# Expert stage: row numbers and expert numbers read in fewer, larger groups of registers

## The diff under test

SyncE reads its row numbers in four groups, of five blocks each, where it had five groups, of 2, 3, 5, 5 and 5 blocks. TensorE reads twelve expert numbers before the first block and eight after `hidden` of block 10, where it read four before the first block and four after `hidden` of blocks 0, 4, 8 and 12.

```diff
-            STARTS, AHEAD = [0, 2, 5, 10, 15, SURE], 1
+            STARTS, AHEAD = [0, 5, 10, 15, SURE], 1
...
             block_expert = {}
+            FIRST_EXPERTS = 12
 
             def load_experts(k, last):
-
-                n = min(4, last - k)
+                n = last - k
                 if n > 0:
...
-            load_experts(0, SURE)
+            load_experts(0, FIRST_EXPERTS)
             keep_busy(BUSY_BEFORE_BLOCKS, bankA[0], ident_h, ch[:, 0:384])
...
                     hidden(k)
-                    if k % 4 == 0:
-                        load_experts(k + 4, k1)
+                    if k == FIRST_EXPERTS - 2:
+                        load_experts(FIRST_EXPERTS, SURE)
                     if k > k0:
                         down(k - 1)
```

## The program it belongs to

```python
x = x + jnp.tanh(g_xattn[0]) * _L0_xattn_ref(_layernorm(x, axis=-1), ctx_1024, ctx_1024, ...)
x = x + jnp.tanh(g_ffn[0]) * _L0_ffn_ref(_layernorm(x, axis=-1), ...)

def _L0_ffn_ref(x, gate_w, gate_b, w1, b1, w2, b2):
    xf = x.reshape(-1, d)                       # 2048 tokens of 128
    logits = xf @ gate_w.T + gate_b
    top1 = jnp.argmax(logits, axis=-1)
    out = jnp.zeros_like(xf)
    for e in range(n_experts):                  # 8 experts, hidden size 512
        h = jax.nn.relu(xf @ w1[e].T + b1[e])
        y = h @ w2[e].T + b2[e]
        out = out + jnp.where((top1 == e)[:, None], y, jnp.zeros((), y.dtype))
    return out.reshape(b, s, d)
```

## Baseline

| | before |
|---|---|
| time, median of 3 runs | 188.9 us (186.54 to 191.26) |
| the profiled execution's own time | 189.89 us |
| its span | 188.1 us |
| TensorE matmul busy | 156.8 us (83%) |
| VectorE, ScalarE, GpSimd busy | 105.2, 84.6, 90.9 us |
| chain of waits, share of TensorE | 51% |
| chain of waits, share of SyncE's queue | 13% |
| its line L265 (register reads) | 5% |
| its lines L343 and L335 (issues of weights and rows) | 4% and 3% |

### Profiler output for the unedited kernel

The page is one execution under the profiler, slowest core; times in us unless marked ns, Lnnn a source line. Parts: engine busy times, 40 slices in busy tenths (PEclk is TensorE's granted clock), DMA queues, the critical chain, the costliest instruction groups (busy, mean ns, idle before and its releaser), DMA issues.

```text
span 188.1 us, 6597 instructions
## 1 busy us (share of the span) xinstructions
PE 156.8 (83%) x2505; PEld 123.6 (66%) x2505; DVE 105.2 (56%) x265; ACT 84.6 (45%) x201; POOL 90.9 (48%) x164
## 2 busy tenths in 40 slices
PE   7789869959799999999998799880799698899940
PEld 2255547637588878888786676550388698898930
DVE  0996857837478787879884415471034254534420
ACT  3269657636366656665665152300134343533400
POOL 8949800000004761688156882415007376767660
PEclk9999999999999999999999657997569999999995
DMA  3985555899100000101010111017574958677210
GB/s 124 275 312 191 197 194 197 263 360 374 57 5 3 3 3 3 60 4 60 4 61 2 63 57 58 32 57 261 198 254 163 316 185 259 223 209 261 99 42 14
DMA packets 17840, 25.89 MB, mean 138 GB/s; under 512 B 2367, under 2 KB 11201, under 8 KB 17809
## 3 DMA queue, kind: packets, MB, share of 16 engines
q1 hardware_dynamic: 16016, 21.71, 34.7%
q0 software_dynamic: 1504, 3.49, 5.2%
q10 hardware_dynamic: 288, 0.27, 0.4%
HBM read 10.23 MB, written 4.69 MB: 79 GB/s over the span
## 4 chain that ended last, share of the span: by engine, by line
PE 51%; SPq 13%; issue 10%; DMA 7%; DVE 7%; POOL 5%; ACT 3%; POOLq 1%; ACTq 0%; DVEq 0%
PE bankU L1094 16%; PE bankA L1010 5%; SPq L265 5%; SPq L343 4%; PE bankX L1117 4%; SPq L335 3%; DMA qk_st<-sorted_rows 3%; PE bankX L1122 3%; PE bankX L1127 3%; POOL out L498 2%; PE bankC L978 2%; DMA x_sb<-in_x 2%; PE bankC L1015 2%; PE bankC L988 2%; PE bankC L1020 2%
## 5 line engine op out<-in xcount | busy, mean ns | idle before, releaser
L747 DVE TENSOR_REDUCE mcol<-bankA 128x8 f16<-128x1024 f32 x32 | 39.1, 1221 | 19.1 <-PE bankA L1010 19.1
L589 ACT ACTIVATE prob<-bankC 128x1024 f32<-128x1024 f32 x32 | 32.7, 1021 | 5.8 <-PE bankC L1020 5.8
L1094 PE MATMUL bankU<-prob,v_sb 128*32 128x128 f32 x512 | 27.9, 290 | 1.9 <-issue 1.5
L1094 PE MATMUL bankU<-prob,one_sb 128*32 128x128 f32 x512 | 27.5, 286 | 2.2 <-issue 2.2
L920 DVE TENSOR_SCALAR qk_st<-bankC,qk_st 128x128 f32<-128x128 f32 x40 | 12.2, 346 | 24.6 <-PE bankC L1232 24.6
L455 POOL TENSOR_TENSOR attnT<-sums,rden 128x128 f32<-128x128 f32 x13 | 6.1, 466 | 37.1 <-DVE rden L758 36.9
L447 POOL DMA_INDIRECT sorted_rows<-token_row,slot x16 | 16.3, 1021 | 15.3 <-DVE slot L835 11.3
L498 POOL DMA_INDIRECT out<-qk_st x20 | 19.8, 990 | 6.5 <-issue 6.5
L1232 PE MATMUL bankC<-qk_st 128*128 128x128 f32 x160 | 22.8, 289 | 0.0
L1232 PEld LDWEIGHTS bankC<-qk_st 128*128 128x128 f32 x160 | 20.8, 203 | 0.2
L669 ACT ACTIVATE qk_st<-bankA 128x128 f32<-128x128 f32 x20 | 5.5, 277 | 34.1 <-PE bankA L1220 34.1
(11 more groups left out here) (135 smaller groups left out, 301.5 us busy)
## 6 DMA issues: line engine op xcount, KB each, us to landing
qk_st<-experts SPq DMA_DIRECT2D x20, 322.0 KB, 3.2
qk_st<-sorted_rows SPq DMA_DIRECT2D x20, 132.0 KB, 2.5
experts<-in_wexp SPq DMA_DIRECT2D x8, 258.0 KB, 5.2
qk_st<-k_part SPq DMA_DIRECT2D x16, 128.0 KB, 2.5
qk_st<-q_part SPq DMA_DIRECT2D x16, 128.0 KB, 2.1
experts<-in_wexp SPq DMA_DIRECT2D x8, 256.0 KB, 5.5
x_sb<-in_x SPq DMA_DIRECT2D x4, 256.0 KB, 6.1
ctx_sb<-in_ctxT SPq DMA_DIRECT2D x4, 256.0 KB, 6.4
```

Source lines behind the costliest of these rows:

```text
L589: act.activation(prob[:, b % 2, s], bankC[:, s], ACT.Exp, scale=SCALE).then_inc(exp_done, 1)
L747: dve.tensor_reduce(mcol[:, b % 2, 2 * SLOT * n:2 * SLOT * (n + 1)].rearrange("p (i w) -> p i w", i=2)[:, :, 0:NG], bankA2[:].rearrange("p ...
L1094: ins = pe.matmul(bankU[SLOT * g:SLOT * g + SLOT, at:at + T], v_sb[:, b, g, i, :] if weights is None else weights, prob[:, b % 2, s], star ...
```

## Expected

The prediction took SyncE's queue as mostly what the expert stage's end waits for. Minus 1.5 us there and 0.4 us from TensorE's loop reads made minus 1.9 us, 187.0 us, range 184.6 to 189.0.

## Timing with the edit

The edit cost 2.5% of the run time.

The kernel with the change took 192.48 us (median of 4 runs, 192.14 to 193.67), the kernel before 188.82 us (median of 4, 186.54 to 191.26). The ratio is 1.0246, with a 95% interval of 1.0139 to 1.0353: slower, by some 2.5%; whether by more or less than 2% the interval leaves open.

The account below looks back on a forecast made before the run.

Parts of the forecast that it names:

- the one on TensorE's reads in the loop: Block loop: three of TensorE's five loads leave, one longer one comes in; gain 0 to 2 us, counted as 0.4.
- slack: Block loop: TensorE otherwise waits for rows, the sixth block's included, so it regains a start delayed 1 to 1.4 us.
- The price of a value on TensorE: Read before the first block: twelve values instead of four cost plus 2.0 to 2.5 us, at SyncE's price per value.
- the step that followed: TensorE's start: a delay of 1 to 1.4 us is regained, since TensorE waits for the sixth block anyway.
- SyncE's 1.5 us: SyncE from the third block on: dropping the second group of row reads brings rows 1.5 us earlier, and the end too.
- hidden behind the scatter: SyncE's first read: three more values add some 0.9 us, about all hidden because the scatter lands 0.88 us later.
- The rival: TensorE's eight further early values cost near 1 us each, first block 6 us late, about 192 us; chance of slower 0.04.

## Looking back

### Why the prediction was wrong

It forecast 187.0 us and counted on a gain in SyncE's queue; the kernel took 192.48 us, outside the range of 184.6 to 189.0.

**The main cause of the measured time** is the second read of TensorE's expert numbers, eight values in the middle of the block loop. It keeps TensorE without work from `hidden` of block 10 to `down` of block 9: 5.42 us from start to start, where 0.9 is usual. Call the expert stage the time from the start of L912, VectorE's last write to `steer`, to the end: it grew from 60.5 to 65.7 us. With these eight values read as four after block 8 and four after block 12, and all else as changed, the kernel took 186.59 us, where TensorE's part of the change alone, measured beside it, took 192.15; the expert stage fell to 59.7 us. Four other kernels kept eight values after block 10 (TensorE's part alone, the early read split, the late eight as two fours back to back, and those with matmuls between); they took 190.1 to 193.7 us. The traces say where: from `hidden` of block 8 to the end it is 38.2 to 39.0 us in all five kernels with the eight values there, and 33.4 to 33.9 us in the three without. SyncE's part alone was not measurably different from before (ratio 1.0034, interval 0.9931 to 1.0137).

**The step that failed** is the one on TensorE's reads in the loop. The prediction said that three of five loads leave the loop and one longer one comes in, and that this is worth a gain of 0 to 2 us, counted as 0.4, because TensorE waits for rows anyway. All four reads of the loop leave it, and the one of eight that comes in cost 7.2 us. The step gave no price to where a stop stands. A short read overlaps with the matmuls already queued: before, four values after blocks 4, 8 and 12 put `down` 2.66, 1.53 and 1.75 us behind `hidden` where 0.9 is usual, so they lost 1.8, 0.6 and 0.9 us, and the layers behind them took 1.06 to 1.15 us. Eight values outlast that work, and 4.5 us are lost. Then three layers take 5.57 us (162.91 to 168.48), at a granted clock of 0.52, where about 2.9 us is usual, 2.7 us more.

The sum comes out. Up to `hidden` of block 8 before and after are level, 27.1 us from the start of L912 in both traces: the start that was 3.0 us later was made up as the reads after blocks 0 and 4 and the waits for rows fell away. From there on before lost 1.5 us to its reads and 0.3 us to a wait for rows, after 7.2 us. The difference of 5.4 us is near the 5.2 us by which the stage grew. These parts are read from the traces. A kernel that was to hold the clock and keep the hole, with eight matmuls in the middle of it, failed to hold it, so what the time would be at the full clock isn't shown.

**Why it was not made up.** The prediction trusted that TensorE has slack because rows come late. Of that slack there was little: before, TensorE waited four times for rows, 1.1 us before the first block and 1.1 us in the whole loop, and after not at all. Behind the hole the chain of waits goes through TensorE and then GpSimd's stores (start us, us, what):

```profile
162.91 2.07 PE bankX L1246 x8
...
166.90 1.64 PE bankU L1246 x8
...
168.57 0.36 DVE qk_st L928
...
169.84 0.99 POOL out L498
```

From there TensorE works without a pause, at 1.89 us a block, and can't catch up; the stores follow at the same pace. Counted from the start of L912, the ninth store began at 32.5 us, even ahead of the 33.0 us of before, the eleventh at 43.5 against 36.8 us, and the last at 59.7 against 54.6 us.

**The price of a value on TensorE** was put at 0.25 to 0.31 us, 2.0 to 2.5 us for eight more, taken from SyncE's read. It was 0.54 us: from the start of L912 to the first matmul behind the read it is 3.99 us with four values (127.59 to 131.58) and 8.29 us with twelve (126.32 to 134.61). The prediction took the load itself as fixed, and it was not: it grew from 2.46 us for four to 4.49 us for twelve, 0.25 us a value; the register instructions behind it make up the rest. On SyncE the price held: three more values in its first read moved the first issue of weights from 1.8 to 2.7 us after the load began, 0.3 us a value, with a load of 1.09 us for two values and 1.18 us for five. The Trainium skill says, on the page "Runtime: NRT & Kernel Launch", in "Instruction fetch mechanics", that a load of registers costs about 200 ns a register, even in bulk. TensorE's two loads, from `steer` in SBUF, are near it at 253 ns a value; SyncE's two, at 32 ns a value, are not. Even so the step that followed held: the late start, 3.0 us instead of the 1 to 1.4 that were expected, was made up by block 8, and splitting that read bought nothing.

**SyncE's 1.5 us.** The mechanism was right in its first part: the merged group brought the rows forward, by 1.2 us (third block and sixth, counted from L912). The wider first read was said to be hidden behind the scatter, and was but for 0.3 us. What failed is that the gain comes off the end. After the first block TensorE waited for rows for 1.1 us in all, less than the 1.5 that were counted. With SyncE's part alone the ratio was 1.0034, and from `hidden` of block 8 to the end its trace has the 33.4 us of before. Ahead of it, its third transpose no longer waited for rows but 0.9 us for TensorE's own read of experts, and three layers ran at the low clock.

**The rival** named in the prediction, some 192 us, had the right time but the wrong place, which is luck: it blamed the eight further values ahead of the first block, at near 1 us each and a start 6 us late. They cost 0.54 us each, the start was 3.0 us late, and nothing of it was left at block 8.

### What to carry to other kernels

Each value that is read into a register had its own price here, 0.3 us on SyncE and 0.54 on TensorE, so merging reads saves only what is fixed, and it turns short stops that hide behind queued work into one that doesn't. Put a large read where the engine waits anyway, as here ahead of the first block; inside a loop keep each read shorter than the work that is already queued. And before a gain on one queue is counted, look how far behind it the next one is: here SyncE alone came 1.2 us earlier, and no gain could be measured.

### What the runs showed of the hardware

- A load of registers from SBUF took 0.28 to 4.85 us. On TensorE's queue it took 1.01 to 2.46 us for four values, 3.16 to 3.77 for eight and 4.49 to 4.85 for twelve. It didn't go by the number of values alone: four took 2.20 to 2.46 us in the wait before the first block and 1.01 to 2.10 inside the loop; five on SyncE took 1.14 to 1.31 us in its first read and 1.47 to 2.31 in later ones. Why wasn't tried.
- After a gap on TensorE of 4.0 to 5.0 us the next two or three layers ran at about half speed (2.07, 1.92 and 1.84 us, or 2.07 and 1.59, where 1.06 is usual), at a granted clock of 0.52 in the trace of the full change. Eight matmuls in the middle of the gap (1.7 us idle ahead of them, 2.0 us behind) left the first layer at 1.15 us, and then the clock fell all the same (1.91 and 1.81 us).
